# One unit order per engine, four half slots for queries and keys, and the first pass on one bank, in a fused attention and expert kernel

## What was changed

`qT` and `kT` grow to four half slots, two batches' worth; the copies into them wait for the second pass of two batches earlier. The first pass of batches 1 to 7 uses `bC[1]` for all 16 units (batch 0 keeps the rotating banks), and the maxima are transposed into `bC[1]` and not `bS[0]`. The output product is written to `bC[0]` and not `bG[0]`. The rope tables are stored without the repetition over heads, and the scale of the scores moves into the exponential. The tanh goes straight into `shd`. The shared pattern and the drains are replaced by one written order for each engine, in which the first pass is wholly in `F`, the maxima's transposition is a unit `N`, an expert tile is three units on TensorE, ScalarE and VectorE, and phase B's preparation `P` has a place of its own. The software DMA queue's scratch area is set to 8192 bytes.

```diff
-PATTERN_A = "ASQAAQAQLTSAATSQSLTSASALQWAAQQAFAWSFWFAFAQFQFAFF"
-DRAIN = { ... }
-FIRST_BANKS = (2,) * 8 + (0, 1, 2, 0, 1, 2, 0, 1)
-FREE_BANKS = (0, 1, 2, 0, 1, 2, 0, 1, 2, 0, 1, 2, 0, 1, 2, 0)
+SLOTS_H = 4
+ORDER = {
+    "tensor": (
+        "LLLQQQQQQQQFQFFFFFFFLLLFFFFFFFFNQQALLLAAQQQQQQAQAAFFAAFAFQQFTLLLFTFTFFWFFQQQQQQFQFWWFFSSFN"
+        "SSFFSAAFSFAAFFAAFFAAFAFQFQTLLLFTFTFFFWQQQQQNQQFWWAFSSAFASAFFASSFAFSFASAFAQFQTFTLLLFFTWFFQQ"
...
+FREE_BANKS = (0, 1, 2) * 5 + (0,)
+FIRST_BANKS = (2,) * 16
...
-        def phase_a(drain_order, *streams):
...
+        def phase_a(order, batch_streams, once):
+            live = {c: itertools.chain.from_iterable(map(f, range(BATCHES))) for c, f in batch_streams.items()} | once
+            for c in order:
+                next(live[c])
...
-            qT, kT = sb("qT", 8 * S, F32R, inner), sb("kT", 4 * S, F32R, inner)
+            qT, kT = sb("qT", SLOTS_H * 4 * S, F32R, inner), sb("kT", SLOTS_H * 2 * S, F32R, inner)
...
+        def slot(b, j):
+            return (2 * b + j) % SLOTS_H
+        def slot_free(b):
+            return at(b - 2, 16, 16)
...
             def stack_copy(b, n):
+                if slot_free(b) > 0:
+                    dve.wait_ge(a_sc2, slot_free(b))
                 dve.wait_ge(a_stT, at(b, 6, n + 1))
...
             def values(b, a):
                 elif a == 0 and b >= 1:
-                    pe.wait_ge(a_clo, b)
+                    pe.wait_ge(o_xm, b)
             def scores(b, u):
                 elif b >= 1:
-                    pe.wait_ge(a_max, at(b, 16, 0))
+                    pe.wait_ge(a_nmT, b)
...
             def first(b):
                 pe.wait_ge(a_ev_act, at(b, 3, 2))
                 pe.wait_ge(a_ev_dve, at(b, 3, 1))
-                for u in range(8):
+                for u in range(16):
+                    if u == 8:
+                        pe.wait_ge(a_ev_act, at(b, 3, 3))
+                        pe.wait_ge(a_ev_dve, at(b, 3, 3))
                     scores(b, u)
                     yield
-            def attend(b):
-                pe.wait_ge(a_ev_act, at(b, 3, 3))
-                pe.wait_ge(a_ev_dve, at(b, 3, 3))
-                for u in range(8, 16):
-                    scores(b, u)
-                    if u % 2:
-                        yield
+            def row_max(b):
                 pe.wait_ge(a_max, at(b, 16, 16))
                 for i in range(4):
-                    ins = tr(bS[0][:, i * P:(i + 1) * P], nmx[:, i * P:(i + 1) * P])
+                    ins = tr(bC[1][:, i * P:(i + 1) * P], nmx[:, i * P:(i + 1) * P])
                 ins.then_inc(a_nm, 1)
                 yield
...
             def output(b):
                 pe.wait_ge(a_clo, b + 1)
...
-                else:
-                    pe.wait_ge(o_xs, b)
                 for t in range(NT):
-                    ins = exact(bG[0][:, t * D:(t + 1) * D], ...
+                    ins = exact(bC[0][:, t * D:(t + 1) * D], ...
...
             def shared(b):
                 pe.wait_ge(o_lo, b + 1)
+                if b >= 1:
+                    pe.wait_ge(o_xs, b)
...
-    nc = _bacc.Bacc("TRN2", target_bir_lowering=False, num_devices=1)
+    nc = _bacc.Bacc("TRN2", target_bir_lowering=False, num_devices=1, dynamic_dma_scratch_size=8192)
```

More of the change, by code:

```diff
@@ L26 @@
 HEADS, KV, G, DH = 16, 8, 2, 16
+SCORE_SCALE = D ** -0.5
 EXPERTS, INTER, TOPK = 8, 176, 2
@@ L66 @@
 TW = KD * FPAD
-LATE = 27968
-TILES_AT = 2 * W_A + 4 * NT * D + 3 * SHID + 4 * 3 * P
+LATE = 30688
+TILES_AT = 2 * W_A + 4 * NT * D + 2 * SHID + 4 * 3 * P
 E_PIECES, E_LOADS = EXPERTS, 4
-PATTERN_A = "ASQAAQAQLTSAATSQSLTSASALQWAAQQAFAWSFWFAFAQFQFAFF"
 AHEAD = 3
[L82 to L86, removed]
-}
@@ L89 @@
-DRAIN_SYNC = "IIIIIwIIIBsBIIIWBIIIuIBIBIBSBIIIBIBIIBIBIBBIBIBIIIBBIIIBBBIBBIBBIIBBIBBIBBBBBBBBBBB"
-FIRST_BANKS = (2,) * 8 + (0, 1, 2, 0, 1, 2, 0, 1)
-FREE_BANKS = (0, 1, 2, 0, 1, 2, 0, 1, 2, 0, 1, 2, 0, 1, 2, 0)
-STEP_0 = "QQQQQQQFFFFQFQLFLFLF"
-PREP_FROM = 3
+SLOTS_H = 4
[3 more added lines that the diff above has]
+        "SSFFSAAFSFAAFFAAFFAAFAFQFQTLLLFTFTFFFWQQQQQNQQFWWAFSSAFASAFFASSFAFSFASAFAQFQTFTLLLFFTWFFQQ"
+        "QQFQWWQNFSSFQAFAFSAFASSFFASFASFAAFFAQFQTFTLLLFFTWFQQQQQNFQQAWWFFASSFAAFSFAFSSFASAASFAQFQFT"
+        "LLLTFTFFFFWNQQQQQQWWQFASSAFFSFAAFSSFASASAAFFFAQFTFQTTFFWFFQQQQQQFQWWNSSFFASAFFASSAFSAAFSFF"
+        "AAFATFTFTFFWFFFWWNSSASASSAASSAAAAATMMMMTTWMMMMMMWWMMMMMMSSMMMMSMMMMMMSSMMMMMSSMMMMMMMMMMMM"
+        "MMMMMMMPMMMMMMMMMMMMMMMMMMMMMMMMMMMMMMMMMMMMMMMMMMMMMMMMMMMMMMMMMMMMMMMMMMMMMMMMMMMMMMMSMM"
+        "M"
+    ),
+    "vector": (
+        "LLLQLQQQQQQQFQLFFFFFFFFFFFFFFFLLLLQQQQQQQQQFLLFFFFTFTLFFTFLFWQQQQQQFQQWFFFWFSFSFSSFFFFFFSS"
+        "QFFFLFTFTFFTFLFQQQQQQWQQWFLWFQFSSFSFFSFSSSFFLFTFFTLLTFFWLFWQQQQQQFWQQFFSSQFFSFFSFSFSSFFFFT"
+        "FFTLTFFWQQQQQQWFQQLFLWFFSSFFFSQSFSSSFFTFTFFFTLFFWQQQQQQWQQWFFSSQFFSFSSSSFFFFFTTFFTFFWQQQQQ"
+        "QFQQFWWQFSSFFSFSSFFFSSFXFTFTFFTFFWFWFWSSSSSSSXTTTMMMWMMWMMMMWMMSSMMMMSMMSMMSMMSSPMMXMMPMMM"
+        "PMMMPMMPMMMMPMMMMPMMMPMMMPMMMPMMMPMMMPMMMMPPMMMMMMMMMMMMMMMMMMMMMMMPPSMMMMM"
+    ),
+    "scalar": (
+        "LLLQQQQQQQLQQLLNQQALLLAQQQQAQAAAQQAAAQQLLLTTTQQQQQWWWSSQQNSSAAAAAAAAAQQLLLTTTQQQQQNWWWAQQS"
+        "SSSAASAASASAAAQQLLLTTTQQQQQWWWNSSSSAASASSAAQQAAAAQQLLLTTTQQQQQNWWWAASSSSAAASSSAQQAAAQQLLLT"
+        "TTQQQQNQWWWASSSSQQASASSAAAAAAQQTTTQQQQQQQWWWNSSSSASAASSAAAAAATTTWWWNSSSSASASASAAAAAATTTMMM"
+        "MMMMMMMMMMWWWMMSSSSMMMMMSMMMMMSSMMMMMMMMMPPPPPMMMPPMMMMMMMPMMPMMMMMMMMMMMMMMMMMMMMMMMMMMMM"
+        "MMMMMMMMMMMMMMMMMMMMMMMMMMMMMMMMMMMMMMMMMMMMMMMMMMMMMMMSSSMMM"
+    ),
+    "gpsimd": (
+        "LQQQQLLLQQLLLQQQQQQQLLLQQQQQQQQQWQSSSSLLLSSSQQQQQQQQQWWWSSSSSSLLLSQQQQQQQQLLLWWWQSSSSSSSQQ"
+        "QQQQQQQWWWLLLSSSSSSSQQQQQQQQWWWQSSSSSSSQQQQQQQQWWWSSSSSSSGWWWQSSSSSSSMWWWMMMMMMMMMMSSSSSSM"
+        "SPPMPMMMPPMMMMMMMPPMMMMPMMMPMMMMMMLLQQQQWWMMMMMMMM"
+    ),
+    "sync": (
+        "LLLwLmwLmxmxLxwwmxwwmxIIIIIImwxIIIwBBIIIIIIIIBIBBBIIIIIBmBBIImBBBIIBIIBIBIIBIBIIBIIIBBBBBB"
+        "BBBBBBIBBBBBBBBB"
+    ),
+}
@@ L126, in build @@
         tri_b = sb("tri_b", 2 * P, BF16)
-        cos0 = sb("rope0_sb", 2 * NT * 192)
+        cos0 = sb("rope0_sb", 2 * NT * 8)
         rb_sb = sb("rb_sb", EXPERTS)
@@ L354, in k_stack, with max_row, q_cols, k_cols @@
             return ks[t][:, :].rearrange("p (h s d) -> p h s d", s=4, d=DH)
-        def max_row(h):
-            return qT[64 * h + 2 * DH:64 * h + 2 * DH + 1, :]
+        def slot(b, j):
+            return (2 * b + j) % SLOTS_H
+        def max_row(h, b):
+            return qT[64 * h + 2 * DH:64 * h + 2 * DH + 1, slot(b, 0) * 4 * S:(slot(b, 0) + 2) * 4 * S]
+        def q_cols(b, a, g):
+            return slot(b, a // 2) * 4 * S + (2 * (a % 2) + g) * S
+        def k_cols(b, a):
+            return slot(b, a // 2) * 2 * S + a % 2 * S
         def q_rep(t):
@@ L370, in k_of, with stack_dst @@
             return raw[t][:, D:D + P].rearrange("p (h d) -> p h d", d=DH)
-        def stack_dst(n):
-            j, t = n // 3, n % 3
+        def stack_dst(b, n):
+            k, t = slot(b, n // 3), n % 3
             if t < NT:
-                return qT[:, :].rearrange("p (k n) -> p k n", n=S)[:, 4 * j:4 * j + 4, t * P:(t + 1) * P]
-            return kT[:, j * 512:(j + 1) * 512].rearrange("p (k n) -> p k n", k=4)
+                return qT[:, :].rearrange("p (k n) -> p k n", n=S)[:, 4 * k:4 * k + 4, t * P:(t + 1) * P]
+            return kT[:, k * 512:(k + 1) * 512].rearrange("p (k n) -> p k n", k=4)
+        def slot_free(b):
+            return at(b - 2, 16, 16)
         def stack_bank(n):
@@ L442, in _, with first_load @@
             sp.dma_start(late, pT[0][:, :]).then_inc(id_zero, 16)
+            def first_load(b):
+                if b + 2 < BATCHES:
+                    sp.wait_ge(a_h, at(b, NT, NT))
+                    sp.dma_start(v2(xL[b % 2], NT), x_b[b + 2]).then_inc(xl_in[b % 2], 16)
+                yield
             def mid_out(b):
@@ L446, in mid_out, with mid_load @@
                 sp.dma_start(xs_b[b], v2(xW[b % 2], NT)).then_inc(xs_out[b % 2], 16)
+                yield
+            def mid_load(b):
                 if b + 2 < BATCHES:
@@ L467, in rows_back, with ids, back @@
                 sp.dma_start(ye_d[i * P:(i + 1) * P, :], yt[i % 4][:, :]).then_inc(m_out[i % 4], 16)
[L469 to L494, removed]
-                else:
-                    rows_out(BATCHES - 2 + "wW".index(c))
+            def ids():
+                for i in range(NTILE):
+                    k = next(k for k in range(3) if i < TABLE_FROM[k + 1])
+                    if i in TABLE_FROM:
+                        sp.wait_ge(m_tab, k + 1)
+                        for n in range(2):
+                            sp.wait_ge(scat[n], 16 * TOPK * NT * len(range(n, BATCHES - 2 + k, 2)))
+                    load_ids(i)
+                    yield
+            def back():
+                for i in range(NTILE):
+                    rows_back(i)
+                    yield
```

(92 more changed lines are left out.)

38 lines of the change are left out of this document (18 added, 20 removed).

## The program it belongs to

```python
x = x + L0_attn(layernorm(x))   # x: [8, 256, 256]
x = x + L0_ffn(layernorm(x))
x = x + L1_attn(layernorm(x))
x = x + L1_ffn(layernorm(x))

def L0_attn(x):                 # 16 query heads, 8 key heads, 16 channels each
    q, k = rope(x @ W_Q.T), rope(x @ W_K.T)
    scores = einsum('bsdkg,btdk->bkgst', q, k) / sqrt(256)
    w = softmax(scores)
    ctx = einsum('bkgst,btdk->bkgsd', w, x @ W_V.T)
    return ctx @ W_O.T

def L0_ffn(X):                  # 8 experts of 176, top 2, and a shared expert of 352
    scores = sigmoid(X @ gate_w.T)
    idx = top_k(scores + router_bias, 2)
    out = sum over the 2 chosen of gate * ((silu(X @ W1[e]) * (X @ W3[e])) @ W2[e])
    return out + (silu(X @ sw1.T) * (X @ sw3.T)) @ sw2.T

def L1_attn(X):                 # linear attention, one sum over the sequence
    Q, K, V = split(X @ W_in.T + b_in)
    A = sum over s of (rope(K) / |rope(K)|) * V
    return (A * rope(Q)) @ W_out.T + b_out + X

def L1_ffn(x):                  # weights quantised to -1, 0, 1
    return (sigmoid(x @ q(w1).T) * (x @ q(w2).T)) @ q(w3).T
```

## Where the time went without the edit

| | before |
|---|---|
| median of 3 runs | 678.35 us (675.37 to 680.68) |
| the profiled execution, its span | 673.6 us |
| TensorE matmul busy | 520.6 us, 77% of the span |
| TensorE weight load busy | 420.4 us, 62% |
| VectorE busy | 419.5 us, 62% |
| ScalarE busy | 278.1 us, 41% |
| GpSimd busy | 281.8 us, 42% |
| shares of the chain that ended last | PE 49%, DVE 23%, ACT 10%, DMA 6%, issue 4% |

### Its profile

One profiled execution on the slowest core, in us unless ns is written; L12 is line 12 of the kernel. 1 busy time (PEld: TensorE's weight loads), 2 busy tenths in 40 slices (PEclk: granted clock), 3 DMA queues, 4 the chain that ended last, 5 costly groups with the idle time before them and its releaser, 6 DMA issues.

```text
span 673.6 us, 10482 instructions
## 1 busy us (share of the span) xinstructions
PE 520.6 (77%) x3562; PEld 420.4 (62%) x3562; DVE 419.5 (62%) x1057; ACT 278.1 (41%) x587; POOL 281.8 (42%) x385
## 2 busy tenths in 40 slices
PE   3565878888888889887767798894367888898866
PEld 2442545656565656556457797884256778887765
DVE  3532646857576767568347856694467778786542
ACT  2415454554637373633422455642023243433322
POOL 3445150736455462612224646521665654433200
PEclk9556969999999999988988989898588999999987
DMA  8500000010201010100341356234411101100000
GB/s 312 247 17 17 1 17 17 24 42 2 64 1 48 1 34 16 34 17 1 97 179 40 114 122 193 75 91 141 126 34 31 48 17 31 49 17 17 17 1 31
DMA packets 31636, 40.09 MB, mean 60 GB/s; under 512 B 9664, under 2 KB 27584, under 8 KB 30688
## 3 DMA queue, kind: packets, MB, share of 16 engines
q1 hardware_dynamic: 26304, 25.83, 11.5%
q0 software_dynamic: 4432, 9.33, 5.3%
q10 hardware_dynamic: 848, 4.26, 1.9%
HBM read 27.25 MB, written 12.03 MB: 58 GB/s over the span
## 4 chain that ended last, share of the span: by engine, by line
PE 49%; DVE 23%; ACT 10%; DMA 6%; issue 4%; ACTq 1%; POOL 1%; SPq 0%; DVEq 0%; POOLq 0%
PE bank_c L1458 4%; ACT pT L817 3%; PE bank_s L1355 3%; DVE nmx L1045 3%; PE bank_s L1489 3%; PE bank_c L1439 3%; PE bank_p L1355 3%; PE bank_g L1359 3%; PE bank_p L1359 2%; PE bank_g L1361 2%; PE bank_g L1360 2%; PE bank_p L1361 2%; PE bank_p L1360 2%; PE bank_p L1734 2%; PE bank_p L1735 2%
## 5 line engine op out<-in xcount | busy, mean ns | idle before, releaser
L817 ACT ACTIVATE pT<-bank_s 128x512 f32<-128x512 f32 x128 | 69.5, 595 | 40.6 <-PE bank_s L1489 40.1
L1045 DVE TENSOR_REDUCE nmx<-bank_c 128x2 f32<-128x512 f32 x75 | 51.6, 688 | 35.1 <-PE bank_c L1458 31.2
L645 POOL DMA_INDIRECT xt<-h_rows,tb_x x39 | 37.7, 967 | 44.2 <-PE bank_s L1355 25.8
L542 POOL TENSOR_TENSOR rt<-raw,rope_sb 128x384 f32<-128x384 f32 x14 | 14.0, 1002 | 93.3 <-ACT raw L754 73.1
L1458 PE MATMUL bank_c<-kT,qT 64*128 64x256 f32 x150 | 39.0, 341 | 15.4 <-DVE nmx L1045 14.8
L1458 PEld LDWEIGHTS bank_c<-kT,qT 64*128 64x128 f32 x150 | 23.3, 194 | 36.9 <-DVE nmx L1045 30.4
L1489 PE MATMUL bank_s<-qT,kT 64*128 64x512 f32 x128 | 36.9, 515 | 10.5 <-ACT pT L817 6.5
L685 POOL DMA_INDIRECT yg<-y_rows,row x32 | 31.6, 989 | 28.4 <-DMA y_rows<-yt 19.8
L1045 DVE TENSOR_REDUCE nmx<-bank_s 128x2 f32<-128x512 f32 x53 | 34.5, 685 | 12.0 <-PE bank_c L1458 6.3
L1745 PE MATMUL bank_c<-w3q,fT_hi 128*128 128x256 f32 x96 | 27.2, 316 | 13.3 <-DVE fT_lo L967 13.3
L1359 PE MATMUL bank_p<-we_hi,mh_hi 128*128 x78 | 29.7, 380 | 9.7 <-DVE mh_lo L967 9.6
(11 more groups left out here) (297 smaller groups left out, 1784.2 us busy)
## 6 DMA issues: line engine op xcount, KB each, us to landing
y_rows<-yt SPq DMA_DIRECT2D x39, 128.0 KB, 1.9
we_raw<-in_w_e SPq DMA_DIRECT2D x4, 1216.0 KB, 12.9
xL<-in_x SPq DMA_DIRECT2D x8, 256.0 KB, 2.9
xW<-in_x SPq DMA_DIRECT2D x8, 256.0 KB, 2.8
h_rows<-hB SPq DMA_DIRECT2D x8, 256.0 KB
x_mid<-xW SPq DMA_DIRECT2D x8, 256.0 KB, 2.2
xB<-x_mid SPq DMA_DIRECT2D x8, 256.0 KB, 4.3
out_y<-xB SPq DMA_DIRECT2D x8, 256.0 KB, 2.1
```

Of the source, the lines that this page charges most:

```text
L645: ops.indirect_dma_start(xt[i % 4][:, :], None, h_d[:, :], bass.IndirectOffsetOnAxis(ap=tb_x[:, i:i + 1], axis=0)).then_inc(m_in[i % 4], 16)
L817: ops.activation(probs(a, h, tc), bS[h], ACT.Exp).then_inc(a_exp, 1)
L1045: ops.tensor_reduce(dst, first_bank(b, u).rearrange("p (st n) -> p st n", st=NT), AX.X, ALU.max, negate=True).then_inc(a_max, 1)
```

## On the chip

New time over old: 1.076, so slower.

The change makes the kernel slower: 727.21 us, median of 4 runs (726.8 to 732.0), against 678.28 us before (675.37 to 680.68, 4 runs). The ratio is 1.076, 95% interval 1.072 to 1.081, that is 49 us. The forecast was 662 us. Some executions of a kernel run at a lower granted clock and take longer than the rest; medians and ranges here are over all executions, ratios and intervals leave these out.

A forecast was written before the change was run, and what follows sets the result against it. TensorE was taken to bound the kernel's repeating attention batches; 678.35 less 15 us for regained idle time, less 6 for start and run-out, plus 5 for dearer transfers and misplaced units, gave about 662 us, range 645 to 682 us.

The forecast's parts named there:

- TensorE bounds the repeating batches: Attention phase: a batch takes 36.8 us, of which TensorE works 31.7 and idles 5.1 us, so TensorE sets the time.
- Sixteen units of 1.3 us are 20.8 us: First pass through one bank: an estimated 1.3 us a unit, 20.8 us for sixteen, fitting if other TensorE work fills gaps.
- Half of the 5.1 us of idle time a batch comes back, 15 us: Repeating attention batches: 2.5 us of TensorE's idle time regained in each of six batches, a gain of 15 us.
- Start and run-out: Stretches 45 to 110 us and 310 to 370 us: a free order fills some idle time, gaining 3 us each.
- The smaller descriptor area: Software DMA queue: indirect transfers may become dearer; 5 us set against the gain for this and misplaced units together.
- The other side, 695 us: Eight first-pass units leaving rotating banks each wait 0.5 us, 4 us a batch over eight batches; slower by over 1%: chance 0.14.
- the 0.78 of the start and the 1.00 of the repeating part: TensorE's granted clock before the change: 0.78 from 45 to 110 us, full clock in the repeating attention batches.

## Review

### Why the prediction was wrong

The main cause is the single bank. With all 16 first-pass units of a batch sent through one PSUM bank and nothing else changed, the kernel takes 756.8 us and not 679.0; with the whole change in the old unit order it takes 760.9 us, and with only the rotating banks put back into that kernel 686.0 us. The new orders save 34 us of this loss, down to 727.2 us. "The seven batches" below is the stretch from the first to the eighth and last add of the output product to xW: 258.1 us before, 324.5 us now.

**TensorE bounds the repeating batches.** Right. A batch takes 46.4 us now against 36.9 us, and it is TensorE that is slower: in seven batches 27.5 us more idle and 38.9 us more busy for about the same matmuls.

**Sixteen units of 1.3 us are 20.8 us and fit into a batch if other TensorE work fills the gaps.** This is the step that failed. The 1.3 us were right: at the full clock, units with nothing between them follow each other 1.3 us apart in the trace. The gaps were not filled: TensorE works through one fixed list, and wherever two first-pass units stand next to each other it stops for 0.8 us until VectorE's 0.69 us maximum has freed the bank. In seven batches these stops were 12.2 us before (23 of them), 38.1 us with one bank in the old order and 28.9 us in the changed kernel (35 of them). The condition "if other work fills the gaps" could have been checked by counting neighbouring F units in the TensorE order of the change: over batches 1 to 7 there are 50 such places in the old order and 30 in the new one.

**Half of the 5.1 us of idle time a batch comes back, 15 us.** Wrong in sign. Over the seven batches idle time grew from 6.1 us a batch (42.9 in all; 5.1 was read in the middle) to 10.1 us. Order did help, but on top of the loss: with one bank in both, the new orders shorten the seven batches by 5.7 us in all.

**Start and run-out give 3 us each.** Right in sign and too small: up to the first output add the changed kernel is 7.3 us faster than before, and behind the last one 7.5 us. Against the changed code in the old order, with one bank in both, it is 19.8 and 8.4 us.

**The smaller descriptor area, set at up to 5 us together with misplaced units.** It had no part that can be seen: the changed kernel is faster behind its last output add, where most of the indirect transfers are, and the gathers of rows take 0.98 us each on GpSimd, 0.97 before. All the smaller parts together, in the old order and banks, cost 0.4% with an interval from -0.2% to 1.1%.

**The other side, 695 us: 0.5 us at each of eight units, 4 us a batch.** The mechanism was right, and so was the size of the wait, but by luck: with one bank and nothing else changed TensorE waits 3.7 us a batch longer for the maxima (38.1 less 12.2 us, over seven), in 4.3 more stops a batch (53 less 23, over seven) and not eight, on average 0.86 us each and not 0.5. There are seven such batches and not eight, since the first keeps its rotating banks. The term that was left out is what the idle time does to TensorE's clock. The granted clock of the seven batches fell from 0.98 to 0.84 with one bank, to 0.85 in the changed kernel, and the same matmuls (1603 of them, 1589 in the changed kernel) took 46 and 39 us longer: more than the idle time itself (24 and 27.5 us). That the clock follows the idle time is shown: with useless matmuls put into those waits the clock came back to 0.97 and the kernel with one bank became 18 us faster, from 756.8 to 738.4 us, though it did more. That puts at least 23 us of the loss in the seven batches on the clock (328.4 us without the useless matmuls, 305.3 us with them); the rest of the 46 us is read from the busy time of the same 1603 matmuls. The prediction had read the 0.78 of the start and the 1.00 of the repeating part and treated them as given.

Why TensorE cannot write one half of the bank while VectorE reads the other: the Trainium skill, "PSUM — Partial Sum Buffer", section "PSUM bank collisions raise a hardware error", says that two engines on one bank and quadrant at the same time are an error even at different columns. No run here shows it; a first pass in half banks was not tried.

What stays open: what the new orders would be worth with the rotating banks. That the bank costs the changed kernel its 49 us is therefore inferred from the old order, where it costs 75 to 78 us, and was not measured in the new one. As they are the two cannot be put together: the rotating units wait for the last exponentials of the batch before, and in TensorE's new order one of them stands ahead of the scores that these exponentials need. It is one unit in the whole order, the ninth of batch 4; with it moved behind two `A` units nothing in TensorE's order stands against the combination. No run tried it. Nor is the changed kernel's lower clock split up further. Of its 27.5 us of more idle time 16.7 us are waits for the maxima. Its waits for the shared expert's normalised input, for the exponentials and for the low part of the attention output are 17.5 us in the seven batches and may have as much part in the clock. With the maximum itself cut from 689 to 422 ns the changed kernel gained 8 us and the kernel before 10 us, so that the length of the maximum is not what sets the two apart.

### What to carry to other kernels

Before a stream of matmuls moves to fewer PSUM banks, count in the order of TensorE how often two of them stand next to each other: each such place costs the evictor's whole time and the handover, here 0.8 us. Then price the idle time twice, once for itself and once for the clock; here, with one bank in the old order, stops of 0.8 us in groups brought 24 us of more idle time and 46 us of more busy time for the same matmuls. When a change moves both the order and the banks, each has to be tried without the other: here the new order saved 34 us and the change still lost 49.

### What the runs showed of the hardware that was not expected

- Idle stretches of only 0.8 us, three in a row with 0.5 us of matmuls between them, were followed within 2 us by a fall of the granted clock from 1.00 to 0.50 (kernel before with one bank, 219 to 225 us). It was back at 1.00 by 228 us, and fell to 0.50 again at 231 us, behind two more such idle stretches. A 360-column matmul went from 0.33 to 0.50 us.
- 336 more matmuls made a kernel of 756.8 us 18 us faster, by holding the clock at 0.97 where it had been 0.84.
- Idle time that merely gets shorter need not bring the clock back: with the maximum cut from 689 to 422 ns the wait for it fell from 28.9 to 19.5 us and the clock stayed at 0.85.
